# Graph layer with an atom stream: one stream bank in eight leaves PSUM by TensorE and ScalarE, three stream rounds behind the last quad

## The diff under test

- In each round one bank (the fourth) is not combined by VectorE. TensorE adds x to it in PSUM by a matmul with the identity, and ScalarE copies the bank into the output rows.
- A load or store has 512 atoms (`GA = 4`), one span, with eight buffers in and four out in place of four and two. The bytes of SBUF and of a packet are the same.
- 24 banks run in three rounds behind the last quad, where eight ran in one; 12 rounds among the quads have six banks.
- Two of the small VectorE operations on the statistics become one.
- The zeroing of the table of sums writes packets of four rows in place of one; their source is a buffer of the row ring, so that the fourth quad waits for the zeroing. The gathers of x are spread over 42 quads in place of 44.

```diff
-GA = 8
-SPANS = 2
+GA = 4
+GB = GA // 2
+BANKS = GROUPS * GB
+FULL = 8
+ACT_BANK = 3
-LATE = 2
-ROUNDS = QUADS + LATE // 2
-LIGHT = tuple(QUADS * (2 * i + 1) // (2 * LATE) for i in range(LATE))
+LATE = 24
+ROUNDS = QUADS + LATE // FULL
+LIGHTS = LATE // GB
+LIGHT = tuple(2 + (QUADS - 2) * (2 * i + 1) // (2 * LIGHTS) for i in range(LIGHTS))
-XS, HS, XG, RN, EN = 4, 2, 21, 4, 2
-GATHER_QUADS = QUADS - 5
+XS, HS, XG, RN, EN = 8, 4, 21, 4, 2
+GATHER_QUADS = QUADS - 7
...
+        zero_rows = row_now[:, RN - 1].rearrange("p j f -> p (j f)")
...
+        act_banks = [first_bank(r) + ACT_BANK for r in range(ROUNDS)]
...
-                sp.dma_start(sums[n * rows:(n + 1) * rows, :].rearrange("(p a) f -> p a f", a=ZERO_A),
-                             zeros[:, :].unsqueeze(1).broadcast_to([P, ZERO_A, ROW])).then_inc(sums_zeroed, 16)
+                sp.dma_start(sums[n * rows:(n + 1) * rows, :].rearrange("(p a j) f -> p a (j f)", a=ZERO_A // JT, j=JT),
+                             zero_rows[:, 0:JT * ROW].unsqueeze(1).broadcast_to([P, ZERO_A // JT, JT * ROW])).then_inc(sums_zeroed, 16)
...
             def norm_stream(q, n):
-                    act.wait_ge(part_summed, part - KC + 1)
+                    act.wait_ge(part_summed, dve_count(bank - KC + 1))
+                    if bank - KC in act_banks:
+                        act.wait_ge(part_copied, act_count(bank - KC + 1))
...
+            def copy_stream(q):
+                bank = act_banks[q]
+                g, a = bank // GB, 2 * (bank % GB)
+                if g >= HS:
+                    act.wait_ge(out_stored[g % HS], 16 * (g // HS))
+                act.wait_ge(lone_added, bank + 1)
+                act.activation(flat(hs[:, g % HS, a:a + 2]), ps_u[:, bank % KC], ACT.Copy).then_inc(part_copied, 1)
...
             for r in range(ROUNDS):
...
                 norm_stream(r, 3)
                 if r < QUADS:
                     first_exp(r)
-                if has_bank(r, 4):
-                    norm_stream(r, 4)
+                norm_stream(r, 4)
+                copy_stream(r)
                 if r < QUADS:
                     copy_edges(r)
...
             def add_lone(q, n):
...
+                ins = pe.matmul(ps_u[:, bank % KC], all_ones[:, :], flat(lone_parts[:, :, :]), start=False,
+                                stop=(n != ACT_BANK), skip_group_check=True)
+                if n == ACT_BANK:
+                    g, a = bank // GB, 2 * (bank % GB)
+                    ins = pe.matmul(ps_u[:, bank % KC], ident[:, :], flat(xs[:, g % XS, a:a + 2]), start=False, stop=True,
+                                    skip_group_check=True)
+                ins.then_inc(lone_added, 1)
...
-                dve.tensor_tensor(st_sum[:, :], me, mo, ALU.add)
-                dve.tensor_tensor(st_b[:, :], stats[:, q % 2, :, 2], stats[:, q % 2, :, 5], ALU.add
+                dve.tensor_tensor(st_two[:, :, :], stats[:, q % 2, :, 1:3], stats[:, q % 2, :, 4:6], ALU.add
...
                 combine(r, 2)
-                combine(r, 3)
```

More of the change, by code:

```diff
@@ L19 @@
 OVERLAP = GROUPS * GR - ATOMS
-LATE = 2
-ROUNDS = QUADS + LATE // 2
-LIGHT = tuple(QUADS * (2 * i + 1) // (2 * LATE) for i in range(LATE))
+GB = GA // 2
[6 more added lines that the diff above has]
+LIGHT = tuple(2 + (QUADS - 2) * (2 * i + 1) // (2 * LIGHTS) for i in range(LIGHTS))
+assert len(set(LIGHT)) == LIGHTS and FULL * ROUNDS == BANKS + LATE
 LOW, HIGH = 256, 392
@@ L43 @@
 BAND = 32
-assert GROUPS == 2 * QUADS and LOW * HIGH > ATOMS and SUM_ROWS == P * ZERO_STEPS * ZERO_A and HC <= P
+assert GROUPS == 4 * QUADS and LOW * HIGH > ATOMS and SUM_ROWS == P * ZERO_STEPS * ZERO_A and HC <= P
 def build(nc, x, src_cols, dst_cols, attr_t, weight_cols, w_in, wf1, bf1, wf2, bf2, wo1, bo1, wo2, bo2, out):
@@ L139, in build @@
         all_ones = sb("all_ones", [P, P], bf16)
-        zeros = sb("zeros", [P, ROW])
         eps_col = sb("eps_col", [P, 1])
@@ L162, in build @@
         out_idx = sb("out_idx", [P, 4, JT], i32)
-        NS = 2 * GA + JT
+        NS = 2 * FULL + JT
         stats = sb("stats", [P, 2, NS, 6])
         st_a = sb("st_a", [P, NS])
-        st_b = sb("st_b", [P, NS])
         st_c = sb("st_c", [P, NS])
-        st_sum = sb("st_sum", [P, NS])
+        st_two = sb("st_two", [P, NS, 2])
         st_var = sb("st_var", [P, NS])
@@ L224, in build @@
         part_summed = sem("part_summed")
+        part_copied = sem("part_copied")
         filt1_done = sem("filt1_done")
@@ L262, in group_rows, with banks_in, first_bank, act_count @@
             base = g * GR - OVERLAP if g else 0
[L263 to L272, removed]
+            return dram[base:base + GR, :].rearrange("(p a) f -> p (a f)", p=P)
+        def banks_in(r):
+            return FULL - GB if r in LIGHT else FULL
+        def first_bank(r):
+            return FULL * r - GB * sum(1 for q in LIGHT if q < r)
+        act_banks = [first_bank(r) + ACT_BANK for r in range(ROUNDS)]
+        def act_count(bank):
+            return sum(1 for b in act_banks if b < bank)
+        def dve_count(bank):
+            return bank - act_count(bank)
         def has_bank(r, n):
-            return n < 4 * groups_in(r)
-        assert first_group(ROUNDS) == GROUPS
+            return n < banks_in(r)
         @block.sync
@@ L284, in load_x @@
             def load_x(g):
-                sp.dma_start(by_span(xs[:, g % XS]), group_rows(x, g)).then_inc(x_loaded[g % XS], 16)
+                sp.dma_start(flat(xs[:, g % XS]), group_rows(x, g)).then_inc(x_loaded[g % XS], 16)
             def load_attr(q):
@@ L299, in _ @@
             load(7, wo2_s[:, :, :], by_chunk(wo2))
-            load_x(0)
-            load_x(1)
+            for g in range(XS // 2):
+                load_x(g)
             load(8, bf1_c[:, :], bf1)
@@ L309, in _ @@
             load(6, wo1_s[:, :, :], by_chunk(wo1))
-            load_x(2)
-            load_x(3)
+            for g in range(XS // 2, XS):
+                load_x(g)
             sp.wait_ge(zero_made, 1)
@@ L314, in _ @@
                 rows = P * ZERO_A
-                sp.dma_start(sums[n * rows:(n + 1) * rows, :].rearrange("(p a) f -> p a f", a=ZERO_A),
-                             zeros[:, :].unsqueeze(1).broadcast_to([P, ZERO_A, ROW])).then_inc(sums_zeroed, 16)
-            spare_a = (OUT_ROWS - ATOMS) // 112
-            sp.dma_start(out[ATOMS:OUT_ROWS, :].rearrange("(p a) f -> p a f", a=spare_a),
-                         zeros[0:112, 0:F].unsqueeze(1).broadcast_to([112, spare_a, F])).then_inc(trash_zeroed, 16)
+                sp.dma_start(sums[n * rows:(n + 1) * rows, :].rearrange("(p a j) f -> p a (j f)", a=ZERO_A // JT, j=JT),
+                             zero_rows[:, 0:JT * ROW].unsqueeze(1).broadcast_to([P, ZERO_A // JT, JT * ROW])).then_inc(sums_zeroed, 16)
+            spare_a = (OUT_ROWS - ATOMS) // (56 * JT)
+            sp.dma_start(out[ATOMS:OUT_ROWS, :].rearrange("(p a j) f -> p a (j f)", a=spare_a, j=JT),
+                         zero_rows[0:56, 0:JT * F].unsqueeze(1).broadcast_to([56, spare_a, JT * F])
+                         ).then_inc(trash_zeroed, 16)
             sp.wait_ge(slots_made, 1)
@@ L331, in _ @@
             for r in range(ROUNDS):
-                for g in range(first_group(r), first_group(r + 1)):
+                ended = range(first_bank(r) // GB, first_bank(r + 1) // GB)
+                for g in ended:
                     if g == GROUPS - HS:
@@ L336, in _ @@
                             load_sums(q)
-                    sp.wait_ge(part_summed, 4 * (g + 1))
+                    sp.wait_ge(part_summed, dve_count(GB * (g + 1)))
+                    if act_count(GB * (g + 1)):
+                        sp.wait_ge(part_copied, act_count(GB * (g + 1)))
                     if g == 1:
                         sp.wait_ge(out_stored[0], 16)
-                    sp.dma_start(group_rows(out, g), by_span(hs[:, g % HS])).then_inc(out_stored[g % HS], 16)
+                    sp.dma_start(group_rows(out, g), flat(hs[:, g % HS])).then_inc(out_stored[g % HS], 16)
                     if g + XS < GROUPS:
                         load_x(g + XS)
-                    if g == first_group(r) and r + 2 < QUADS:
+                    if g == ended[0] and r + 2 < QUADS:
                         sp.wait_ge(filt1_done, r + 1)
@@ L457, in norm_edges @@
                 for j in range(JT):
-                    c = 2 * GA + j
+                    c = 2 * FULL + j
                     ins = act.activation(h_rows[:, j], xg[:, q % XG, j], ACT.Relu,
@@ L463, in norm_stream @@
             def norm_stream(q, n):
-                g, k = first_group(q) + n // 4, n % KC
-                part = 4 * g + n % 4
+                bank = first_bank(q) + n
+                g, k = bank // GB, bank % KC
                 if n == 0:
                     act.wait_ge(norm_ready, q + 1)
-                if part < KC:
+                if bank < KC:
                     act.wait_ge(lone_opened, 1)
                 else:
```

(90 more changed lines are left out.)

## The computation

```python
h = jnp.maximum(_layernorm(x, axis=-1), 0.0)
hw = h @ W_in2f
Wij = (ssp(edge_attr @ Wf1 + bf1) @ Wf2 + bf2) * edge_weight     # ssp(x) = softplus(x) - log(2)
m = segment_sum(hw[dst] * Wij, src, num_segments=100000)
m = ssp(m @ Wo1 + bo1) @ Wo2 + bo2
return x + h + m
```

## Baseline

| | before |
|---|---|
| median of 3 runs | 1409.6 us (1408.11 to 1411.58) |
| the profiled execution | 1415.11 us, span 1413.3 us |
| VectorE (DVE) busy | 1128.2 us, 80% |
| ScalarE (ACT) busy | 942.7 us, 67% |
| TensorE (PE) busy | 1218.8 us, 86% |
| GpSimd (POOL) busy | 1048.0 us, 74% |
| DMA | 348.04 MB, mean 246 GB/s |

### Profiler output for the unedited kernel

One profiled execution on the slowest core, in us unless ns is written; L12 is line 12 of the kernel. 1 busy time (PEld: TensorE's weight loads), 2 busy tenths in 40 slices (PEclk: granted clock), 3 DMA queues, 4 the chain that ended last, 5 costly groups with the idle time before them and its releaser, 6 DMA issues.

```text
span 1413.3 us, 19159 instructions
## 1 busy us (share of the span) xinstructions
PE 1218.8 (86%) x5619; PEld 831.8 (59%) x5619; DVE 1128.2 (80%) x3437; ACT 942.7 (67%) x1867; POOL 1048.0 (74%) x804
## 2 busy tenths in 40 slices
PE   7878888889888888888888888884599999999993
PEld 2224566666666666666666666663376767666672
DVE  8998999999999999999999999993145545454542
ACT  0005899998999999999998999994243434344340
POOL 8877777777677777777777677754188888888886
PEclk9988999999999999999999999997799999999997
DMA  9999899998999999999998999994578787777765
GB/s 307 363 367 350 267 302 303 307 307 251 301 301 301 304 309 305 300 302 311 302 298 253 304 298 301 301 294 80 165 126 144 130 144 131 144 140 134 143 102 56
DMA packets 168873, 348.04 MB, mean 246 GB/s; under 512 B 20960, under 2 KB 105920, under 8 KB 168768
## 3 DMA queue, kind: packets, MB, share of 16 engines
q1 hardware_dynamic: 96640, 268.78, 55.8%
q0 software_dynamic: 72128, 78.02, 33.3%
HBM read 163.21 MB, written 183.53 MB: 245 GB/s over the span
## 4 chain that ended last, share of the span: by engine, by line
DVE 44%; POOL 23%; issue 15%; DMA 13%; PE 2%; ACT 1%; SPq 0%; DVEq 0%; POOLq 0%; ACTq 0%
POOL out_rows L434 19%; DVE stats L802 11%; DVE hs L978 10%; DMA segment_sums<-row_now,add_idx 9%; DVE stats L809 3%; DVE high_hot L858 3%; DVE edge_a L988 3%; DVE equal L947 3%; DMA xs<-in_x 3%; DVE msg L970 3%; DVE low_hot L857 3%; POOL segment_sums L405 2%; DVE edge_a L983 1%; POOL look_now L395 1%; POOL xg L385 1%
## 5 line engine op out<-in xcount | busy, mean ns | idle before, releaser
L475 ACT ACTIVATE ps_u<-xs,shift,rstd 128x256 f32<-128x256 f32 x784 | 406.4, 564 | 76.8 <-PE ps_u L631 47.6
L405 POOL DMA_INDIRECT segment_sums<-row_now,add_idx x196 | 314.8, 1606 | 143.4 <-DMA segment_sums<-row_now,add_idx 83.1
L434 POOL DMA_INDIRECT out_rows<-xg,out_idx x196 | 317.2, 1618 | 91.0 <-issue 62.7
L802 DVE BATCH_NORM_STATS2 stats<-xs 128x6 f32<-128x256 f32 x784 | 268.7, 409 | 3.7 <-DMA xs<-in_x 3.7
L978 DVE TENSOR_TENSOR hs<-ps_u,xs 128x512 f32<-128x512 f32 x392 | 258.3, 679 | 12.8 <-PE ps_u L636 12.7
L385 POOL DMA_INDIRECT xg<-in_x,dst_i x196 | 216.1, 1103 | 59.6 <-issue 58.0
L395 POOL DMA_INDIRECT look_now<-slot_table,look_idx x196 | 194.1, 990 | 62.1 <-issue 55.5
L636 PE MATMUL ps_u<-lone_parts,all_ones 128*128 128x512 bf16 x392 | 143.4, 386 | 69.0 <-ACT ps_u L475 66.1
L1061 DVE TENSOR_SCALAR edge_a<-edge_a 128x1024 f32<-128x1024 f32 x49 | 35.6, 727 | 195.9 <-ACT edge_a L560 195.9
L664 PE MATMUL ps_f<-wf_s,edge_a 128*128 128x256 f32 x784 | 182.3, 386 | 0.0
L760 PE MATMUL ps_u<-wo_s,edge_b 128*128 128x256 f32 x784 | 179.1, 382 | 2.4 <-DVE xg L1078 2.4
(11 more groups left out here) (131 smaller groups left out, 1919.9 us busy)
## 6 DMA issues: line engine op xcount, KB each, us to landing
xs<-in_x SPq DMA_DIRECT2D x98, 1024.0 KB, 8.3
out_rows<-hs SPq DMA_DIRECT2D x98, 1024.0 KB, 5.3
segment_sums<-zeros SPq DMA_DIRECT2D x5, 5280.0 KB, 48.3
row_now<-segment_sums SPq DMA_DIRECT2D x49, 528.0 KB, 3.8
attr<-in_attr_t SPq DMA_DIRECT2D x49, 128.0 KB
xg<-in_x,dst_i POOLq DMA_INDIRECT x196, 5.7
look_now<-slot_table,look_idx POOLq DMA_INDIRECT x196
segment_sums<-row_now,add_idx POOLq DMA_INDIRECT x196
```

Source lines behind the costliest of these rows:

```text
L405: pool.indirect_dma_start(sums[:, :], at(add_idx[:, q % RN, j:j + 1]), row_now[:, q % RN, j], None, compute_op=ALU.add).then_inc(added, 16)
L434: pool.indirect_dma_start(out[:, :], at(out_idx[:, q % 4, j:j + 1]), f_out_rows[:, q % 4, j], None, compute_op=ALU.add).then_inc(out_added ...
L475: ins = act.activation(ps_u[:, k, bass.ts(i, F)], xs[:, g % XS, a], ACT.Relu, bias=shift[:, q % 2, c:c + 1], scale=rstd[:, q % 2, c:c + 1])
L802: ins = dve.bn_stats(stats[:, q % 2, h * GA + a], xs[:, g % XS, a])
```

## Measured

New time over old: 1.0254, so slower.

The changed kernel takes 1444.97 us (median of four runs, 1441.24 to 1449.28) against 1408.86 us for the kernel before: the ratio is 1.0254, 95% interval 1.0218 to 1.029. It is 36 us slower. Where runs of one kernel lie more than 1.5% above its fastest, its ratio leaves them out.

What follows compares the result with a forecast made beforehand. GpSimd's chain of adds was taken to bound the start of the second stage, losing most of the stream's 45 to 50 us. Landing gains of perhaps 15 us less 8 us for late rounds gave about -7 us: 1403 us, range 1386 to 1421.

Steps and rivals of the forecast that it cites:

- GpSimd decides when the second stage starts: End of the first stage: GpSimd's pair-by-pair adds, each behind the last landing, set its end, so most stream gain is lost.
- some 40: Change of stages, kernel before: the last add lands at 998.88 us, some 40 us behind VectorE's last quad.
- VectorE, ScalarE and TensorE would allow about 1 us a round: Stream rounds: from about 17.2 to about 16.2 us, 45 to 50 us over 49 quads, most of it expected lost.
- at most 0.8: TensorE in each stream round: the change adds at most 0.8 us of work.
- 0.6 + 0.4 us: VectorE per round: one combine of eight leaves (0.60 us), and sixteen more banks move behind the last quad.
- What can gain is the landing, perhaps 15 us: GpSimd's adds: sixteen banks fewer in the crowded stretch, smaller transfers and an earlier first load gain perhaps 15 us.
- The late banks cost 8 us: Three end rounds run while the last adds land: some five pairs at 1.5 us, a cost of 8 us.
- The way to the other side: Quicker rounds load the DMA engines more; each of 98 pairs takes 0.13 us longer, 12 us: 1422 us; slower had chance 0.24.

## Afterwards

### Why the prediction was wrong

The prediction was 1403 us with a range of 1386 to 1421; the kernel took 1444.97 us against 1408.86.

**The main cause.** The second stage waits until GpSimd's last add into the table of sums has landed. It landed at 1032.90 us in place of 998.88, and from there both kernels need the same 414.5 us: those 34 us are the loss of the profiled runs. GpSimd issues a pair of adds only when the pair before has landed; from 300 to 900 us it stood 66.8 us for landings in place of 39.5, and a pair came every 9.07 us in place of 8.78. The last quad's row indices were made at 979.0 us in place of 972.1, so 7 of the 34 us come from the stream; the last add was issued 50.1 us behind them in place of 22.9, so 27 us come from the adds. With one add of each pair left out, the changed kernel fell from 1444.97 to 1418.86 us, the last quad's indices stayed at 980.0, and the second stage followed the stream instead. A second loss lies just below that one: with half the adds in both, the changed kernel is still 22.5 us behind the kernel before (1418.86 against 1396.34). Its last quad is 10 us later, and three rounds of stream, not one, lie between the last quad and the second stage, another 13.5 us.

**"GpSimd decides when the second stage starts": right.** The prediction read this from the last add at 998.88 us with the loads of the sums right behind it. The run with half the adds bears it out for the changed kernel, in which taking work from GpSimd alone gave 26 us. One reading beside it was off: the last add lands 27 us behind VectorE's last quad (998.88 against 972.1) and not "some 40".

**"VectorE, ScalarE and TensorE would allow about 1 us a round": wrong, and the first step that failed.** The prediction added up each engine's busy time and found 16.2 us at most. The full round went from 17.1 to 17.41 us, and the mean of all rounds, with the twelve shorter ones, from 17.03 to 17.16. The bank by TensorE and ScalarE, put alone on the kernel before, made that 13.7 us slower (1423.64 against 1409.93), and its last quad came 14.4 us later. The stream is a ring: a norm by ScalarE, a matmul by TensorE, a combine, and the bank is free for the norm after next. A bank's stay there was 0.39 us of TensorE and 0.60 of VectorE. The moved bank stays for the constant row and then for x:

```profile
559.24 0.38 PE L660 MATMUL ps_u<-lone_parts,all_ones 128*128 128x512 bf16 x1
559.46 1.02 PE L664 MATMUL ps_u<-xs,ident 128*128 128x512 f32 x2
560.32 0.59 PE L725 MATMUL ps_f<-msg,equal 128*128 128x256 f32 x2
```

That is the changed kernel's timeline: 1.02 us for x in fp32, and what stands behind it in the queue starts 0.86 us after it, so the "at most 0.8" that was put down for TensorE's work was close. What was missing was not the work but the waiting. On VectorE in the same kernel (start, us, what, idle before):

```profile
582.04 0.69 DVE L1011 TENSOR_TENSOR hs<-ps_u,xs 128x512 f32<-128x512 f32 x1 [1.19 <-PE ps_u L660]
...
585.78 0.69 DVE L1011 TENSOR_TENSOR hs<-ps_u,xs 128x512 f32<-128x512 f32 x1 [1.05 <-PE ps_u L660]
```

VectorE waits twice, 2.2 us in this round. Over the 35 rounds from 300 to 900 us it waits 35.7 us for TensorE's constant row, 1.0 us a round, where it waited 4.2 us before: that is the whole 0.6 + 0.4 us that was to leave it. With the bank alone on the kernel before, TensorE's share of the chain that ended last was 28% where it had been 2%. In the changed kernel the sixteen matmuls of a quad start at 569.17 us and run 3.72, and the two constant-row matmuls that stand behind them start at 572.72. The Trainium skill, "PSUM — Partial Sum Buffer", section "Engine vs sequencer instructions", states that matmuls start and complete in program order; these rows agree.

**"What can gain is the landing, perhaps 15 us": wrong in sign, and the step that cost most.** No row stood behind the 15 us. The traffic did fall (288 against 297 GB/s from 300 to 600 us), and the adds fell behind all the same, by 27 us in place of a gain. Neither bytes nor the DMA engines' busy share foretold it. They do not fall behind evenly: in the changed kernel a quad's first add starts 29 us behind its indices at quad 16 (458.8 against 429.9) and still 28 at quad 28 (664.3 against 636.0), and then 50 at quad 41 (909.4 against 859.2), which is nearly all that the ring of four quads' rows allows. In the kernel before it is 13 us at quads 16 and 28, and 22 at quad 41. By single parts: with the bank and 24 late banks together, but transfers of 1 MB as before, GpSimd waited 29.9 us for landings and the kernel took 1423.11 us. The rest of the change (transfers of 512 KB, wide zero packets, gathers over 42 quads, groups that let rounds have six banks, one small operation in place of two) adds 22 us to that, and 9 us when it stands alone (1419.66): there the last quad comes 5 us earlier than in the kernel before (966.8) and the last add 3.4 us later (998.4). So these parts, small in the account, are what lets the adds slip, and they do it most where the stream has the bank and the late banks too. Which of them it is was not told apart: putting only the size back ran into waits for x of its own. Nor is it that every add simply lands later beside half-size transfers: with half the adds in both kernels an add took 5.7 us at the median in the changed one and 7.6 in the kernel before. Why the adds slip in some stretches and hold in others stays open. The Trainium skill, "DMA: Bandwidth & Descriptors", section "Issuing engines are not separate DMA queues", states that DMAs of SyncE and GpSimd run on the same 16 DMA engines and interleave. The landing of an add fits: 3.8 to 3.9 us behind the stream's end, 5.9 us at the median and up to 8.9 beside it.

**"The late banks cost 8 us": the size is not settled, and the place was wrong.** The prediction charged them only with slower last adds. In the changed kernel the pairs that start beside the late rounds (977.6, 987.7, 994.5 and 1001.2 us) take 10.1, 6.8, 6.7 and 6.6 us, where one takes 6.4 to 6.5 in silence: 4.4 us together. With 8 late banks in place of 24 the changed kernel took 1434.83 us, 10 us less, though the two intervals overlap. In its trace the last quad is 6.8 us later (985.8 against 979.0) and the last add 12.1 us earlier (1017.0 against 1029.1): most of what the 24 cost was lost ahead of the last quad, where twelve rounds have six banks. What was also missed is that the second stage's first matmul stands behind the last constant-row matmul of the late rounds in TensorE's queue: in the changed kernel with half the adds it begins at 1008.03 us, 1.7 us after the start of the last norm of a late round. Shorter adds would have met this limit next.

**The way to the other side was named with the wrong reason.** It was "quicker rounds load the DMA engines more", with 0.13 us more for each pair and 1422 us. The rounds were not quicker and the load was lower; the pairs came 0.29 us further apart nonetheless, and the last quad came 7 us later.

### What to carry to other kernels

Where several in-order engines pass a few PSUM banks in a ring, the sum of each engine's busy time is only a floor: follow one bank through the ring, with the queue that each step stands in, before taking work from the engine that looks full. Where a chain of dependent DMAs sets the end, count its waits for landings first (here 98 pairs, so 0.1 us each is 10 us), and treat each change to the size and time of the other transfers as a change to that chain. Work that is put behind the last round of the main loop is free only up to the moment that the next stage would begin, in the queue of every engine that the next stage uses (here 13.5 us of stream lay there once the adds were out of the way).

### What the runs showed of the hardware

- An fp32 matmul with the identity over 128x512 is recorded as two of 593 ns and takes 1.02 us at a granted clock of 1.00 (300 to 600 us); the bf16 one of the same size takes 0.38 us.
- One kernel can take quite different times on one chip: the kernel before with 24 late banks took 1407.06, 1423.02, 1445.69 and 1444.59 us. The changed kernel with half its adds kept within 6.3 us over ten runs. What decides it no trace here shows.
- An add lands 3.8 us behind the start of its issue when the stream is silent. Beside the stream it took 5.9 us at the median and up to 8.9 in the changed kernel, 5.7 and up to 7.9 there with half the adds, and 7.6 and up to 9.8 in the kernel before with half the adds.
